# Input halves made by ScalarE, another order of projections and transposes, and moved filler work in an attention and FFN kernel

**Profile.** One profiled execution on the slowest core, in us unless ns is written; L12 is line 12 of the kernel. 1 busy time (PEld: TensorE's weight loads), 2 busy tenths in 40 slices (PEclk: granted clock), 3 DMA queues, 4 the chain that ended last, 5 costly groups with the idle time before them and its releaser, 6 DMA issues.

```text
span 280.1 us, 6356 instructions; the slowest of 8 cores (277.7 to 280.1 us)
## 1 busy us (share of the span) xinstructions
PE 249.3 (89%) x2107; PEld 186.3 (67%) x2107; DVE 221.4 (79%) x721; ACT 176.1 (63%) x418; POOL 161.1 (58%) x333
## 2 busy tenths in 40 slices
PE   2966897797979779999999989899999979999996
PEld 1734355464555548778776768688776759998995
DVE  5875679999899999998787989996939597676431
ACT  2556778779588675785838595958629587521310
POOL 6558994878659394828565394919294642232131
PEclk9999999999999989999999999999999999999999
DMA  5999999996000200000000001000000000000000
GB/s 79 161 184 242 212 230 230 236 242 183 2 1 0 61 0 2 0 4 1 2 0 2 19 1 40 0 4 4 1 2 19 0 21 2 1 2 1 19 2 19
DMA packets 6896, 15.63 MB, mean 56 GB/s; under 512 B 1424, under 2 KB 3568, under 8 KB 6736
## 3 DMA queue, kind: packets, MB, share of 16 engines
q0 software_dynamic: 2304, 5.24, 12.4%
q1 hardware_dynamic: 4560, 9.99, 12.4%
HBM read 19.60 MB, written 0.52 MB: 72 GB/s over the span
## 4 chain that ended last, share of the span: by engine, by line
PE 60%; ACT 14%; DVE 11%; issue 5%; POOL 5%; DMA 4%; ACTq 0%; POOLq 0%; DVEq 0%
PE bank L1320 17%; PE bank L1282 8%; PE bank L1332 7%; PE bank L1273 6%; PE bank L1405 5%; PE bank L1294 5%; PE bank L1240 4%; ACT raw L730 4%; ACT cat L613 4%; DMA w_attn<-in_w_blocks 3%; PE bank L1198 3%; DVE stats L865 3%; ACT raw L563 2%; PE bank L1453 2%; ACT qkT L554 2%
## 5 line engine op out<-in xcount | busy, mean ns | idle before, releaser
L1282 PE MATMUL bank<-w_attn,xp 128*128 128x512 f16 x192 | 50.6, 390 | 13.2 <-DVE xp L811 4.9
L1320 PE MATMUL bank<-xnT,w_up 128*128 128x128 f32 x448 | 55.1, 277 | 0.0
L1320 PEld LDWEIGHTS bank<-xnT,w_up 128*128 128x128 f32 x448 | 52.3, 192 | 1.2
L459 POOL TENSOR_TENSOR act_ff<-gu,combs 128x256 f32<-128x256 f32 x28 | 21.0, 755 | 50.2 <-DVE gu L908 37.8
L865 DVE BATCH_NORM_STATS2 stats<-raw 128x6 f32<-128x128 f32 x192 | 40.9, 278 | 3.9 <-ACT raw L563 3.9
L1282 PEld LDWEIGHTS bank<-w_attn,xp 128*128 128x128 f16 x192 | 16.7, 99 | 37.4 <-issue 13.6
L613 ACT ACTIVATE cat<-bank,inv_smooth 128x128 bf16<-128x128 f32 x128 | 35.7, 383 | 5.5 <-PE bank L1294 5.5
L554 ACT ACTIVATE qkT<-bank,vec,ln_scale 128x512 f32<-128x512 f32 x48 | 35.8, 780 | 0.1
L501 POOL TENSOR_SCALAR raw<-raw,rstd,shift 128x128 f32<-128x128 f32 x64 | 32.8, 523 | 1.8
L563 ACT ACTIVATE raw<-bank 128x512 f32<-128x512 f32 x48 | 27.7, 601 | 7.8 <-PE bank L1282 5.5
L1273 PE MATMUL bank<-w_kv,condT 128*128 128x512 f32 x64 | 30.8, 604 | 0.0
(11 more groups left out here) (137 smaller groups left out, 458.7 us busy)
## 6 DMA issues: line engine op xcount, KB each, us to landing
w_attn<-in_w_blocks POOLq DMA_DIRECT2D x12, 256.0 KB, 11.6
w_kv<-in_kv_blocks SPq DMA_DIRECT2D x4, 512.0 KB, 10.1
w_proj<-in_proj_blocks POOLq DMA_DIRECT2D x4, 512.0 KB, 17.4
w_up<-in_w1T SPq DMA_DIRECT2D x1, 1760.0 KB, 14.3
w_up<-in_w3T SPq DMA_DIRECT2D x1, 1760.0 KB, 25.4
w_down<-in_w SPq DMA_DIRECT2D x1, 1664.0 KB, 32.8
xin<-in_x SPq DMA_DIRECT2D x4, 128.0 KB, 6.4
cin<-in_cond SPq DMA_DIRECT2D x4, 128.0 KB, 5.6
```

Source lines behind the costliest of these rows:

```text
L1282: last = nc.tensor.matmul(dst, xp[:, ty, part, c, :], w_attn[:, i, c, :], start=(c == 0 and part == 0), stop=(c == KC - 1 and part == 1))
L1320: last = nc.tensor.matmul(dst, w_up[:, w, c, at:at + P], xnT[:, fu % 2, c, :], start=(c == 0), stop=(c == KC - 1))
```

**Timings so far.**

- time of 3 runs, median (lowest to highest): 282.0 us (281.4 to 282.91)
- profiled execution, its own time and span: 281.81 us, 280.1 us on core 7, the slowest (277.7 to 280.1)
- TensorE (PE) busy: 249.3 us, 89%
- VectorE (DVE) busy: 221.4 us, 79%; 14.79 of 15 us from 45 to 60, 17.45 of 18.9 from 60 to 78.9
- ScalarE (ACT) busy: 176.1 us, 63%
- GpSimd (POOL) busy: 161.1 us, 58%
- TensorE idle, by stretch: 5.9 us in 0 to 15, 4.2 in 15 to 30, 2.5 in 30 to 45, 2.5 in 45 to 60, 3.1 in 60 to 78.9, 0.8 in 78.9 to 91, 3.3 in 91 to 102.6, 5.9 in 102.6 to 256.5, 3.0 after
- granted TensorE clock, core 7: 1.00 in every one of these stretches but 102.6 to 119.7, where it is 0.90; mean of the span 0.994
- the first tile's high halves on ScalarE (L591): 388 ns each, of 128x128
- high halves on VectorE (L803), low halves (L811): 243 ns and 343 ns each, 24 of each
- transposes of 128x128 f32 (L1240), of the form of the dummies: 0.87 us for eight in the chain of waits, 1.79 us for sixteen up matmuls of 128x128

**Computes.**

```python
x = x + attn(layernorm(x), ctx)
x = x + ffn(layernorm(x))

def attn(h, cond):                      # 16 query heads, 8 key/value heads of 128
    h = ln(h) * w + b
    q, k, v, qx = (fp8_linear(h, W, w_scale, in_scale) for W in (wq, wk, wv, wqx))
    kx, vx = split(cond @ w_kv_x.T)
    core = gqa(ln(q), ln(k), v)         # 64 tokens of a sequence attend to each other
    xout = gqa(ln(qx), ln(kx), vx)      # and to 64 tokens of context
    return fp8_quantise(concat(core, xout), smooth) @ wproj.T * scales

def fp8_linear(x, wq, w_scale, in_scale):
    xq = fp8(bf16(clip(x / in_scale, -448, 448)))
    return (xq * in_scale) @ wq.T * w_scale

def ffn(h):                             # softmax gate, top 2 of 8 experts of width 176, shared part of 352
    y = sum(topk_weight * expert(h)) + shared(h)      # silu(h @ w1) * (h @ w3) @ w2
```

**Modification.** ScalarE makes the high halves of queries, keys and values in a tile's last quad, and those of the cross queries in its second; VectorE keeps the low halves, which for queries, keys and values now stand in its program where the high ones stood. In the first tile the high halves of values and cross queries are signalled one by one. For tiles 2 and later each projection is followed by a transpose group. In the drain of tile 2 one up unit moves ahead of everything else in its step and one down unit moves forward, and the last down unit of tile 2 moves ahead of the spreading of tile 3's weights. Four places get more dummy matmuls (21 more in all), and two early quads evict their third block earlier.

```diff
--- before.py
+++ after.py
@@ -59,10 +59,10 @@
 UP_AT = {(0, "early"): (0,), (0, "mid"): (1,), (1, "early"): (2,), (1, "mid"): (3,), (1, "late"): (4,), (2, "early"): (5,),
          (2, "mid"): (6,)}
 DOWN_AT = {(1, "mid"): (0,), (1, "late"): (1,), (2, "early"): (2,), (2, "mid"): (3,), (3, "early"): (4, 5), (3, "end"): (6,)}
-UP_AT_DRAIN = {(0, "mid"): (0,), (0, "late"): (1,), (1, "fill"): (2,), (1, "mid"): (3,), (1, "late"): (4,), (2, "early"): (5,), (2, "late"): (6,)}
+UP_AT_DRAIN = {(0, "head"): (0,), (0, "late"): (1,), (1, "fill"): (2,), (1, "mid"): (3,), (1, "late"): (4,), (2, "early"): (5,), (2, "late"): (6,)}
 GATE_AT_DRAIN = {(0, "mid"): (0,), (1, "early"): (1,), (1, "mid"): (2,), (1, "late"): (3,), (2, "early"): (4,), (3, "early"): (5, 6)}
 TANH_AT_DRAIN = {(0, "mid"): (0,), (1, "early"): (1,), (1, "mid"): (2,), (1, "late"): (3,), (2, "early"): (4,), (2, "mid"): (5,), (3, "early"): (6,)}
-DOWN_AT_DRAIN = {(1, "late"): (0,), (2, "early"): (1,), (2, "late"): (2, 3), (3, "end"): (4, 5)}
+DOWN_AT_DRAIN = {(1, "late"): (0,), (2, "early"): (1,), (2, "late"): (2, 3), (3, "fill"): (4,), (3, "end"): (5,)}
 UP_AT_LAST = {(0, "early"): (0, 1), (0, "mid"): (2,), (0, "late"): (3,), (1, "early"): (4,), (1, "mid"): (5,), (1, "late"): (6,)}
 TANH_AT_LAST = UP_AT_LAST
 GATE_AT_LAST = {(0, "early"): (0,), (0, "mid"): (1, 2), (0, "late"): (3,), (1, "early"): (4,), (1, "mid"): (5,), (1, "late"): (6,)}
@@ -218,6 +218,7 @@
         spread_done, up_done, down_done = sem("spread_done"), sem("up_done"), sem("down_done")
 
 
+        high_ready, cross_high = sem("high_ready"), sem("cross_high")
         zT_ready, condT_ready, raw_ready, v_ready = sem("zT_ready"), sem("condT_ready"), sem("raw_ready"), sem("v_ready")
         qkT_ready, exp_done, pT_ready, cat_scaled = sem("qkT_ready"), sem("exp_done"), sem("pT_ready"), sem("cat_scaled")
         xnT_ready, gexp_done, combT_ready = sem("xnT_ready"), sem("gate_exp_done"), sem("combT_ready")
@@ -590,7 +591,7 @@
                         for c in range(KC):
                             last = act.activation(xp[:, ty, 0, c, :], xq[:, ty, c, :], ACT.Copy,
                                                   scale=in_factor[:, ty, c:c + 1])
-                    last.then_inc(first_high, 1)
+                        last.then_inc(first_high, 1)
 
 
                 def spread_out(q):
@@ -628,14 +629,26 @@
 
                 if has(t, j):
                     evac_raw(0)
-                if has(t, j):
-                    evac_raw(1)
-                if has(t1, j1):
-                    evac_T(0)
-                if has(t, j):
-                    evac_raw(2)
-                if has(t1, j1):
-                    evac_T(1)
+                if t < 2:
+                    if has(t, j):
+                        evac_raw(1)
+                    if (t, j) in EVICTED_AHEAD:
+                        evac_raw(2)
+                    if has(t1, j1):
+                        evac_T(0)
+                    if has(t, j) and (t, j) not in EVICTED_AHEAD:
+                        evac_raw(2)
+                    if has(t1, j1):
+                        evac_T(1)
+                else:
+                    if has(t1, j1):
+                        evac_T(0)
+                    if has(t, j):
+                        evac_raw(1)
+                    if has(t1, j1):
+                        evac_T(1)
+                    if has(t, j):
+                        evac_raw(2)
                 if (t, j) == (0, 0):
                     first_halves(5, first_others, (TV, TX))
                 if has(t1, j1):
@@ -655,6 +668,19 @@
                     t3, j3 = back(t, j, 3)
                     act.wait_ge(pv_done, by(4, t3, j3 + 1))
                     act.activation(pT[:, :, :].rearrange("p g n -> p (g n)"), bank[T_BANK[1]][:, :], ACT.Copy).then_inc(pT_ready, 1)
+                if has(t) and t > 0 and j == 1:
+                    act.wait_ge(xx_step, by(8, t, 6))
+                    act.wait_ge(proj_done, by(16, t - 1, 16))
+                    for c in range(KC):
+                        last = act.activation(xp[:, TX, 0, c, :], xq[:, TX, c, :], ACT.Copy, scale=in_factor[:, TX, c:c + 1])
+                    last.then_inc(cross_high, 1)
+                if has(t) and has(t + 1) and j == 3:
+                    act.wait_ge(xqkv_step, by(8, t + 1, 6))
+                    act.wait_ge(proj_done, by(16, t, 8))
+                    for ty in (TK, TQ, TV):
+                        for c in range(KC):
+                            last = act.activation(xp[:, ty, 0, c, :], xq[:, ty, c, :], ACT.Copy, scale=in_factor[:, ty, c:c + 1])
+                    last.then_inc(high_ready, 1)
 
                 if (t, j) == (-1, 2):
                     act.wait_ge(z_transposed, 1)
@@ -952,7 +978,7 @@
                     first_low(first_high, 2, TV).then_inc(first_others, 1)
 
                 def first_cross():
-                    first_low(first_high, 2, TX).then_inc(first_others, 1)
+                    first_low(first_high, 3, TX).then_inc(first_others, 1)
                     dve.wait_ge(first_others, 7)
                     dve.sem_inc(xqkv_step, 8)
                     dve.sem_inc(xx_step, 8)
@@ -970,10 +996,16 @@
 
 
                 if has(t) and t > 0 and j == 1:
-                    xhi, xlo = split_input(xx_step, t, (TX,))
+                    def xlo():
+                        dve.wait_ge(cross_high, by(1, t - 1, 1))
+                        first_low(xx_step, by(8, t, 6), TX).then_inc(xx_step, 2)
                 yhi = ylo = nothing
                 if has(t) and has(t + 1) and j == 3:
-                    yhi, ylo = split_input(xqkv_step, t + 1, (TQ, TK, TV))
+                    def yhi():
+                        dve.wait_ge(high_ready, by(1, t, 1))
+                        for ty in (TK, TQ, TV):
+                            last = first_low(xqkv_step, by(8, t + 1, 6), ty)
+                        last.then_inc(xqkv_step, 2)
 
                 due = ffn(t - 2) and j == 0
 
@@ -1370,21 +1402,36 @@
                     pe.wait_ge(pad_zeroed, 4)
                 if (t, j) == (0, 0):
                     keep_busy(9)
+                feed("head")
                 if has(t, j):
                     project(0)
                 if (t, j) == (0, 0):
                     keep_busy(6)
-                if has(t, j):
-                    project(1)
-                if has(t1, j1):
-                    transpose_qk(0)
-                if has(t, j):
-                    project(2)
-                if has(t1, j1):
-                    transpose_qk(1)
+                if t < 2:
+                    if has(t, j):
+                        project(1)
+                    if has(t1, j1):
+                        transpose_qk(0)
+                    if has(t, j):
+                        project(2)
+                    if (t, j) == (0, 1):
+                        keep_busy(4)
+                    if has(t1, j1):
+                        transpose_qk(1)
+                else:
+                    if has(t1, j1):
+                        transpose_qk(0)
+                    if has(t, j):
+                        project(1)
+                    if has(t1, j1):
+                        transpose_qk(1)
+                    if has(t, j):
+                        project(2)
                 if has(t1, j1):
                     transpose_qk(2)
                 feed("early")
+                if (t, j) == (1, 3):
+                    keep_busy(6)
                 if ffn(t - 1) and j == 3:
                     pe.wait_ge(ln2_step, by(3, t - 1, 3))
                     pe.wait_ge(combs_ready, by(NB, t - 2, NB))
@@ -1395,6 +1442,8 @@
                     pe.wait_ge(qkT_ready, by(12, t1, 3 * j1 + 2))
                     pe.wait_ge(cat_scaled, by(8, t3, 2 * j3 + 2))
                     transposes(T_BANK[1], lambda i: probs[:, i, :], 4).then_inc(p_transposed, 1)
+                if (t, j) == (0, 1):
+                    keep_busy(5)
                 if has(t1, j1):
                     pe.wait_ge(qkT_ready, by(12, t1, 3 * j1 + 3))
                     t4, j4 = back(t, j, 4)
@@ -1411,7 +1460,7 @@
                     pe.wait_ge(qkT_ready, by(12, t1, 3 * j1 + 3))
                     transposes(T_BANK[0], lambda i: zln[:, i * P:i * P + P], 2).then_inc(z_transposed, 1)
                 if (t, j) == (0, 0):
-                    keep_busy(3)
+                    keep_busy(9)
                 if has(t, j):
                     project(3)
                 if has(t) and j == 0:
@@ -1453,12 +1502,13 @@
                         last = nc.tensor.matmul(bank[S_BANK][:, 0:H], catq[:, i, :], w_proj[:, 8 * j3 + i, :],
                                                 start=(i == 0), stop=(i == 7))
                     last.then_inc(o_done, 1)
+                if last_tile(t - 2) and j == 0:
+                    down(t - 3, NU - 1)
                 if ffn(t - 2) and j == 0:
                     spread(0)
                     spread(1)
                     if last_tile(t - 2):
```

(1 more changed line is left out.)

**Estimate beforehand.** TensorE bounds the kernel over most of its length, working 249.3 of 280.1 us. Terms 3.5 + 1 + 1 + 1.7 - 0.8 + 0.5 = 6.9 us, partly overlapping, so 6: 276 us, between 273.2 and 280.5.

**After the run.** The edit saved 1.6% of the run time.

The changed kernel takes 277.65 us (median of 4 runs, 277.39 to 277.85) against 281.7 us for the kernel before (281.35 to 282.91) on the same chip: a ratio of 0.9835 with a 95% interval of 0.9801 to 0.9868, 4.05 us faster by the medians (whose own quotient, 0.9856, lies inside the interval). The prediction was 276 us.

What follows compares the result with a forecast made beforehand.

Steps and rivals of the forecast that it cites:

- TensorE's idle time: Over most of the kernel: TensorE is the bound, so only its idle time, about 31 us, can be won.
- The split: Next tile's inputs at a tile's last quad: high halves on ScalarE, low ones made earlier, 3.5 us of TensorE's waits back.
- this danger: At the projections after the split: they may then wait for the previous quad's evictions, so 3.5 of 4.9 us counted.
- The ScalarE part: ScalarE before a last quad's exponential: six copies at 388 ns, 2.3 us, fit into 3.02 us of idle time.
- Shorter VectorE work: From 45 to 78.9 us, where VectorE is over 90% busy: less work there gives about 1 us more.
- The order: Tiles 2 and 3: a transpose between projections covers part of 4.1 us of waiting for an eviction, 1 us.
- the slower case: Dummies all delay matmuls (2.3 us), first transposes wait 0.8 us in eight quads, gains shrink to 4: 286.7 us; slower 0.05.
- The drain: Drain: first up unit ahead of the transposes gives 1.2 us, earlier down units perhaps 0.5, counted as 1.7 us.
- The reason given: Drain: the up unit goes ahead of transposes where TensorE waited 0.30 and 0.99 us, for 1.2 us.
- The dummy matmuls: 21 more on TensorE, 2.3 us in all: most fall into waits, 0.8 us charged.
- a clock kept up: From 102.6 to 119.7 us (0.90 granted): dummies may spare the low clock, worth up to 1.7 us, counted 0.5.

**Why the prediction was right, and where its terms were not.**

The main cause of the 4.05 us is one gain in tiles 2 and 3, which takes both parts, the split on ScalarE and the order with transposes between projections. On an undisturbed core (core 3) the stretch of tiles 2 and 3, from the exponential of quad 6 to that of quad 14, fell from 121.31 to 117.92 us, 3.4 us. With the split put back on VectorE alone it took 120.15 us, with the old order put back alone 120.16, and with both put back 121.13. Either part alone therefore brings 1.0 us (121.13 less 120.15 or 120.16), and the two together 3.2. The second cause is the clock: the slowest core before, core 7, lost 1.3 us more in this stretch (122.61 us) at a lower clock, and no core of the changed kernel did.

- **TensorE's idle time sets the end in tiles 2 and 3.** Right. On the undisturbed core its listed waits from 100 to 222 us fell from 5.3 us (1.83, 0.24, 0.54, 0.45, 1.02, 0.24, 0.54, 0.45) to 1.8 us (0.73, 0.20, 0.42, 0.41), 3.5 us, and the stretch by 3.4.
- **The split was to give back 3.5 of the 4.9 us waited for low halves.** This term was mis-sized: in tiles 2 and 3 the split is worth 1.0 us by itself, and 2.2 us when the new order stands. With the old order the wait of 1.83 us for the low halves became one of 1.53 us for the eviction of the first projection, since ScalarE evicts it only after its normalising (1.65 us). The prediction named this danger and took off 1.4 us, too little. In the first two tiles, which keep the old order, little came of it: at the second tile's first projections a wait of 1.43 us for low halves turned into one of 1.44 us for an eviction. The ScalarE part was right: six copies took 1.85 us, within its idle time.
- **Shorter VectorE work was to bring 1 us more in the first 79 us.** Wrong by most of it: from the exponential of quad 1 to that of quad 6 (37 to 98 us before) the kernel became 0.3 us shorter (60.41 to 60.07). The waits for low halves there passed to ScalarE's evictions: besides the 1.43 us, one of 0.73 us became 0.28 us for low halves and 0.76 for an eviction that had cost 0.27.
- **The order was to bring 1 us.** Alone it brings 1.0 us; its real worth is that it keeps the split's gain. The price foreseen for it in the slower case, transposes that wait 0.8 us for normalising in each of eight quads, was paid once at that size (0.73 us), and otherwise at 0.20, 0.42 and 0.41 us for ScalarE's part.
- **The drain was to give 1.7 us.** It gave 0.7: with the old drain the last stretch took 58.61 us instead of 57.87 (the kernel 278.56 us). The reason given is not borne out. The up unit fills the gaps of 0.25 and 1.04 us ahead of the transposes, but TensorE then waits 0.53 and 0.25 us for `qkT`, 0.64 for the combined weights and 0.68 for their transposed copy, and its waits in the last stretch add up to 2.3 us either way. Where the 0.7 us come from stays open.
- **The dummy matmuls were to cost 0.8 us and to give back 0.5 by the clock.** By themselves they cost little: with the old eviction put back and the dummies kept, the stretch from quad 0 to 1 is as long as before, 9.69 us, and without them quads 1 to 6 took 59.84 instead of 60.07. Their clock effect is real, but at another place than foreseen: without them five cores fell to a clock of 0.83 from 20 to 30 us, where 32 score matmuls took 1.98 us instead of 1.15. Without them the kernel took 278.28 us, 0.6 us longer, with intervals that overlap, so whether they pay in sum is not settled.
- **Not in the sum: a loss of 1.3 us in the step of quad 1.** The third block is evicted earlier there, GpSimd starts sooner, VectorE's four normalising instructions take 2.29 us instead of 1.06, and TensorE waits for them 1.52 us instead of 0.29. With the old eviction alone put back the kernel took 276.38 us. Without the dummies the loss is nearly gone too, on cores at full clock (9.93 us), so it takes both. It is 1.3 of the 1.65 us by which the prediction of 276 us was too low.
- **The slowest core gained more than the others.** Before, core 7 ended at 280.1 us and the quickest at 277.7. Core 7 had waited 1.83 us for low halves, and its next eight projections took 3.51 us where core 3 needed 1.89, under a clock of 0.83 from 100 to 110 us. On core 2 (279.7 us) VectorE waited 2.32 us for the load of the next input, in which the change has no part. The fall of the clock at that place was seen on 7 of 24 cores in the profiles of the three kernels that have the wait of 1.83 us (the kernel before, the split undone, both undone), and on none of 40 in the five that don't. All the executions behind the ratios agree: a mean clock below 0.997 stands on 41 of 80 cores with the split undone and 26 of 80 with both undone, and on 1 of 144 in the four kernels that keep the split and the dummies (the changed one and those with the old order, drain or eviction). The prediction counted 0.5 us for a clock kept up, by the dummies. At this place the removed wait does it: with the dummies in and the split undone, four cores still fell.

Altogether, from the slowest core before (core 7, 280.1 us) to the slowest after (core 1, 276.0 us): tiles 2 and 3 gave 4.7 us (122.61 to 117.93), of which 3.4 are waits and 1.3 the clock, quads 1 to 6 gave 0.3 and the last stretch 0.7; the collision took 1.3, and a first exponential that came at 29.20 instead of 28.90 us took 0.3. That is 4.1, against 4.05 measured. Of the terms, those for split, VectorE and order, 5.5 us, came to 3.7, the drain's 1.7 to 0.7, the clock's 0.5 to 1.3, and the collision was in none. That the total fell inside the range owes something to luck: terms that were too large stood against a clock term that was too small and a loss that was not foreseen.

**What to carry to other kernels.**

A wait that is removed is worth only the distance to the next wait in the same engine's program. Look on the engine that is to release the next one: here ScalarE's eviction stood 1.5 us behind the wait that was taken away, and the gain came only when work that does not need that eviction was put between. When several parts are changed at once, undo each alone and both together; losses of 2.2 us for either and 3.2, not 4.5, for both tell of a gain that the two share. A filled gap is no gain by itself either: in the drain the waits opened again elsewhere, to the same sum of 2.3 us. And of every operation moved earlier ask which engine starts sooner by it, and whose instructions it will then meet.

**What the runs showed of the hardware.**

VectorE and GpSimd held each other up, and the order of their starts decided which waited. Four `tensor_scalar` of 128x128 f32 on VectorE took 1.06 us when they began 0.18 us before GpSimd's group, and 2.29 us when they began 0.54 us behind it; the fourth lasted 1.09 us against a GpSimd `tensor_tensor` of 1.04 us that had started 0.02 us before. It isn't the start of the groups alone: without the dummies VectorE began 0.36 us behind GpSimd's group and still took 1.15 us, as GpSimd's probabilities came only after VectorE's fourth. The kernel before shows it elsewhere: on core 2 a `tensor_scalar` of 128x256 bf16 that began 0.04 us behind GpSimd's probabilities lasted 1.08 us; on core 3, where the probabilities came 1.2 us behind it, it lasted 0.40. The Trainium skill, "SBUF — State Buffer", section "Who interferes with whom", says that in a two-port mode of VectorE the one that issues first gets the shared ports for its whole instruction and the other is blocked; the fourth instruction, 1.09 us, agrees. No run here shows the mode that VectorE was in.

TensorE's clock fell in two places: from 100 to 110 us behind a wait of 1.83 us, and from 20 to 30 us without the added dummies, where TensorE had waited 1.49, 0.19, 0.29, 0.88, 0.58 and 0.87 us between groups (0.83 granted in either stretch). The second fall stands on one core of the kernel before too, core 1, behind waits of 1.87, 0.19, 0.91 and 1.09 us. The clock fell on some cores and not on others with the same program and the same waits, and a single wait of 1.53 us for an eviction, with the old order put back, brought it down on none of eight. Inside the fall the granted clock is 0.50 (core 7 before, 104 to 106 us; core 0 without the dummies, 26 to 28 us), the lower of two levels. Matmuls there took 1.98 us for 1.15 and 3.51 for 1.89, 1.7 and 1.9 times as long. The Trainium skill, "TensorE: Matmul & The Clock Gate", section "What's actually happening", gives two states, 1.2 and 2.4 GHz, so a factor of 2; the granted clock of 0.50 agrees, and the two groups stay somewhat under the factor. By quad 14 a fall had cost the core 1.3 us before (122.61 against 121.31 us).
